# A paired recurrence with repeated values, unsplit early projections and no GpSimd in an RWKV and cross-attention block

## The diff under test

- GpSimd does one memset. The low part of a weight is made by VectorE, the high part by ScalarE, a whole unit (1024 columns) at a time.
- The recurrence goes in 32 pairs of steps. The values are stored to a buffer in HBM, and one DMA for each pair, issued by ScalarE into a ring of 4, reads two rows back, repeated over the 16 partitions of each head. VectorE does the inflow of a pair in one instruction, two scans, and the multiply by r.
- The projections of the first layer, and the keys and values of heads 0 to 15, are float32 products of the raw weights and inputs, with no split. Heads 0 to 2 are made before the recurrence, 3 to 11 and three quarters of the gate projection in it, 12 to 15 behind the norms that follow.
- Keys and values of heads 18 to 22 and 26 to 31 are made in halves of six matmuls spread over fifteen heads of each attention; 16, 17 and 23 to 25 in the turns. All have a home of their own.
- Scores, probabilities and context are float32, unsplit. The turns have dummy matmuls (`keep_clock`).

```diff
-KV_TURN = (([], [], [], [10], [11, 12]), ([], [21], [], [22], [23]), ([], [], [], [], []))
-KEY_AT = {0: 13} | {2 * u - 26: u for u in range(14, 21)} | {2 * u - 32: u for u in range(24, HEADS)}
+REP_RING = 4
+NE = 16
+RECUR_HEADS = range(3, 12)
+KV_TURN = (([], [], [], [16], [17]), ([], [23], [], [24], [25]), ([], [], [], [], []))
+MADE_IN = (range(18, 23), range(26, HEADS))
...
-    def split_low(pool, kind, number):
-        for n in SPLIT_AT.get((kind, number), ()):
-            for piece in range(2):
-                pool.wait_ge(w_hi[piece], n + 1)
-                nc.gpsimd.tensor_tensor(w_piece(n, 1, piece), raw_piece(n, piece), w_piece(n, 0, piece).bitcast(F32),
-                                        ALU.subtract).then_inc(w_lo, 1)
+    def split_high(act, kind, number):
+        for n in HIGH_AT.get((kind, number), ()):
             wait_raw(act, n)
+            nc.scalar.activation(w_high[n % RING][:, :], raw[n % RING][:, :], ACT.Copy).then_inc(w_hi, 1)
+
+    def split_low(dve, kind, number):
+        for n in LOW_AT.get((kind, number), ()):
+            dve.wait_ge(w_hi, n + 1)
+            nc.vector.tensor_tensor(w_low[n % RING][:, :], raw[n % RING][:, :], w_high[n % RING][:, :].bitcast(F32),
+                                    ALU.subtract).then_inc(w_lo, 1)
...
+    def early_key(pe, u, ctx, c):
...
+        off = (u % 2) * E + c * P
+        mm = nc.tensor.matmul(K_B, early(unit)[:, off:off + P], ctx[:, c, :], start=c == 0, stop=c == C - 1)
...
     def gpsimd(pool):
         nc.gpsimd.memset(zeros[:, :, :], 0.0).then_inc(zero_ready, 1)
-        for n in range(NT):
-            pool.wait_ge(scanned, n + 1)
-            nc.gpsimd.tensor_tensor(state(n), state(n), r_t[:, n // RS, :], ALU.mult).then_inc(weighted, 1)
...
+        def store_values(part, first, last):
+            act.wait_ge(proj_out, C + last)
+            nc.scalar.dma_start(v_home[first:last, :, :].rearrange("c p t -> p c t"), v_t[:, first:last, :]
+                                ).then_inc(v_stored[part], 16)
+
+        def repeat_values(p):
+            c, q = divmod(p, PC)
+            if p >= REP_RING:
+                act.wait_ge(inflow_ready, p - REP_RING + 1)
+            if p in (0, PC):
+                act.wait_ge(v_stored[c], 16)
+            rows = v_home[c, :, :].rearrange("(h j) t -> h (j t)", j=RS)[:, 2 * q * N:2 * q * N + 2 * N]
+            nc.scalar.dma_start(v_rep[p % REP_RING][:, :, :].rearrange("p j t -> p (j t)"),
+                                rows.unsqueeze(1).broadcast_to([CH, RS, 2 * N])
+                                ).then_inc(v_repeated[p % REP_RING], 16)
...
+        def inflow_pair(p):
+            c = p // PC
+            dve.wait_ge(first_set, p // 2 + 1)
+            dve.wait_ge(v_repeated[p % REP_RING], 16 * (p // REP_RING + 1))
+            nc.vector.tensor_tensor(pair_of(inflow, p)[:, :, :, 1:L],
+                                    seqs(k_t, c)[:, :, 0:L - 1].unsqueeze(1).broadcast_to([P, 2, GB, L - 1]),
+                                    v_rep[p % REP_RING][:, :, :].rearrange("p j (b t) -> p j b t", b=GB)[:, :, :, 0:L - 1], ALU.mult
+                                    ).then_inc(inflow_ready, 1)
...
+        def weigh_pair(p):
+            dve.wait_ge(scanned, p + 1)
+            nc.vector.tensor_tensor(pair_of(states, p), pair_of(states, p), both(r_t[:, p // PC, :]), ALU.mult
+                                    ).then_inc(weighted, 1)
...
+        for p in range(AHEAD, NP + 2):
+            if p < NP:
+                inflow_pair(p)
+            if AHEAD <= p - 1 < NP:
+                scan_pair(p - 1)
+            if p - 2 >= AHEAD:
+                weigh_pair(p - 2)
...
-                sel = sel_v[:, n % RS, :]
-                nc.tensor.matmul(SPREAD_B[n % 4], sel, v_s[0][:, n // RS, :], start=True, stop=False)
-                nc.tensor.matmul(SPREAD_B[n % 4], sel, v_s[1][:, n // RS, :], start=False, stop=True).then_inc(v_spread, 1)
+        for p in range(NP + READ_LAG):
+            if p < NP:
+                for n in range(RECUR_PRODUCTS[p], RECUR_PRODUCTS[p + 1]):
+                    early_product(n)
...
         def head(g):
-            query_low(g)
             if g % H:
-                prob_low(g - 1)
+                s.split_low(dve, "head", g - 1)
             maximum(g)
-            s.split_high_dve(dve, "head", g)
-            if g % H:
-                add_context(g - 1)
             normalise(g)
```

More of the change, by code:

```diff
@@ new lines, with whole, spread_halves @@
+NE = 16
+PRE_SLOTS = 12
+RECUR_HEADS = range(3, 12)
+KV_TURN = (([], [], [], [16], [17]), ([], [23], [], [24], [25]), ([], [], [], [], []))
+MADE_IN = (range(18, 23), range(26, HEADS))
+def whole(heads):
+    return [(kind, u, half) for u in heads for kind in "kv" for half in range(2)]
+def spread_halves():
+    at = {}
+    for a, heads in enumerate(MADE_IN):
+        halves = whole(heads)
+        hosts = range(a * H + a, a * H + H - 1)
+        for n, g in enumerate(hosts):
+            at[g] = halves[len(halves) * n // len(hosts):len(halves) * (n + 1) // len(hosts)]
+    return at
@@ new lines @@
+HALVES_AT = spread_halves()
+EARLY = ([(("k", 0), 3, 0), (("v", 0), 3, 1), (("k", 1), 9, 0)] + [(("r", W_V, half), 6, half) for half in range(2)]
+         + [(("v", 1), 9, 1)] + [(("r", n, half), slot, half) for n, slot in ((W_K, 5), (W_R, 7), (W_G, 8)) for half in range(2)]
+         + [((kind, pair), pair - 2, half) for pair in range(2, 5) for half, kind in enumerate("kv")]
+         + [(("r", W_O, half), 4, half) for half in range(2)]
+         + [(("k", 5), 3, 0), (("v", 5), 3, 1)]
+         + [(("r", n, half), slot, half) for n, slot in ((W_FR, 6), (W_FK, 5), (W_FV, 7)) for half in range(2)]
+         + [(("k", 6), 8, 0), (("v", 6), 8, 1), (("k", 7), 9, 0), (("v", 7), 9, 1)])
@@ L74, in weight_steps @@
+FIRST_EARLY = 2 * RING
+SLOT_LOADS = [sum(slot == i and half == 1 for _, slot, half in EARLY) for i in range(RING)]
+def weight_steps():
+    steps = [((name, 0), []) for name in ("recur", "group", "wo", "norm2", "fk", "fr", "fv")]
     for a in range(ATT):
-        steps.append((("turn", a), sum(KV_TURN[a], []), sum(KV_TURN[a], []), None))
+        steps.append((("turn", a), whole(sum(KV_TURN[a], []))))
         for g in range(a * H, a * H + H):
-            steps.append((("head", g), [KEY_AT[g]] if g in KEY_AT else [], [VALUE_AT[g]] if g in VALUE_AT else [], None))
@@ L78, in weight_steps @@
-    steps.append((("turn", ATT), [], [], None))
-    return steps + [(("mlp", j), [], [], None) for j in range(FC)]
+            steps.append((("head", g), HALVES_AT.get(g, [])))
+    steps.append((("turn", ATT), []))
+    return steps + [(("mlp", j), []) for j in range(FC)]
 STEPS = weight_steps()
@@ L88, in weight_units @@
     first, last = {}, {}
-    for n, ((kind, number), keys, values, r) in enumerate(STEPS):
+    for n, ((kind, number), halves) in enumerate(STEPS):
         used = []
@@ L94, in weight_units @@
             used.append(("mlp", number))
[L95 to L98, removed]
+        used += [(kv, u // 2) for kv, u, _ in halves]
         for unit in used:
@@ L127, in split_steps, with halves_made, heads_done @@
             step = max(step, min(free + late, first - 1), free)
[L128 to L141, removed]
+        assert step <= first - (unit[0] in ("qo", "mlp"))
+        high.setdefault(STEPS[step][0], []).append(n)
+        low.setdefault(STEPS[step][0], []).append(n)
+    return high, low
+HIGH_AT, LOW_AT = split_steps()
+def halves_made(number):
+    return STEPS[STEP_AT[("head", number)]][1]
+def heads_done(kind, number):
+    return [u for kv, u, half in halves_made(number) if kv == kind and half == 1]
 def weights_and_keys(nc, sb, sem, psum, w_in):
@@ L240, in split_high_act @@
-    def split_high_act(act, kind, number):
-        for n in SPLIT_AT.get((kind, number), ()):
-            wait_raw(act, n)
[L243 to L248, removed]
+    early_home = [whole, raw]
+    early_sem = [early_loaded, raw_loaded]
@@ new lines, in weights_and_keys, with early, wait_early, wait_user @@
+    early_at = {unit: (slot, half, 1 + (n >= FIRST_EARLY))
+                for n, (unit, slot, half) in enumerate(EARLY)}
+    def early(unit):
+        slot, half, _ = early_at[unit]
+        return early_home[half][slot][:, :]
+    def wait_early(pe, unit):
+        slot, half, times = early_at[unit]
+        pe.wait_ge(early_sem[half][slot], 16 * times)
+    def wait_user(eng, unit):
+        kind, m = unit[0:2]
+        if kind == "r":
+            eng.wait_ge(*r_used[m])
+        elif kind == "qo":
+            eng.wait_ge(o_mm, m + 1)
+        elif kind == "k":
+            eng.wait_ge(k_mm, 2 * m + 2)
+        elif kind == "v":
+            eng.wait_ge(v_mm, 2 * m + 2)
+        else:
+            eng.wait_ge(f2_mm, m + 1)
@@ new lines, in load_early, with wait_raw, load_unit @@
+    def load_early(sp, n):
+        unit, slot, half = EARLY[n]
+        if n >= FIRST_EARLY:
```

(159 more changed lines are left out.)

761 lines of the change are left out of this document (295 added, 466 removed).

## What the kernel has to compute

```python
xk, xw, xv, xr, xg = (xm[:, :, j] for j in range(5))          # mixes of x and its shift
w = jnp.exp(-jnp.exp(time_decay + jnp.tanh(xw @ td_w1) @ td_w2)).reshape(b, l, h, s_)
r, k, v = xr @ Wr.T, xk @ Wk.T, xv @ Wv.T
g = jax.nn.silu(xg @ Wg.T)
def step(s, rkvw):
    r_t, k_t, v_t, w_t = rkvw
    a = k_t[..., :, None] * v_t[..., None, :]
    out = jnp.einsum('bhi,bhij->bhj', r_t, u * a + s)
    s = a + w_t[..., :, None] * s
    return (s, out)
x1 = x + group_norm(out) * g @ Wo.T
x2 = x1 + sigmoid(xr2 @ Wfr.T) * (square(relu(xk2 @ Wfk.T)) @ Wfv.T)
# second layer, twice, then the MLP
qh, kh, vh = h @ wq + bq, kv_in @ wk + bk, kv_in @ wv + bv    # kh, vh with one more row
weights = softmax(einsum('bqhk,bthk->bhqt', qh, kh) / scale)
x = res + einsum('bhqt,bthk->bqhk', weights, vh) @ wo + bo
x = x + gelu(h @ w_fc1 + b_fc1) @ w_fc2 + b_fc2
```

## Baseline

| | before |
|---|---|
| measured, median of 3 (us) | 579.95 (575.36 to 580.87) |
| profiled execution, span of its slowest core (us) | 576.8 |
| spans of the 8 cores (us) | 561.5 to 576.8 |
| TensorE busy | 494.9 us, 86%, 3194 matmuls |
| VectorE busy | 414.1 us, 72% |
| ScalarE busy | 233.6 us, 41% |
| GpSimd busy | 309.5 us, 54% |
| granted TensorE clock, slowest core | 0.920 |
| DMA | 56.35 MB, mean 98 GB/s |
| chain that ended last | TensorE 55%, VectorE 28%, issue 10%, ScalarE 5% |

### One profiled run, no edit

How to read it: one execution, slowest core, us unless ns; L and a number is a source line. 1 busy time by engine, 2 the same in 40 slices (tenths; PEclk the granted TensorE clock), 3 DMA queues, 4 the chain that set the end, 5 groups by cost and what they waited for, 6 DMA issues and landing times.

```text
span 576.8 us, 8852 instructions; the slowest of 8 cores (561.5 to 576.8 us)
## 1 busy us (share of the span) xinstructions
PE 494.9 (86%) x3194; PEld 436.7 (76%) x3194; DVE 414.1 (72%) x789; ACT 233.6 (41%) x633; POOL 309.5 (54%) x261
## 2 busy tenths in 40 slices
PE   7799866777779977798799999797999999877996
PEld 5469854555557866797798989786989899757996
DVE  4697989999967679855567677755576776527773
ACT  3634600000026332534455555534555555425541
POOL 0184945555535837820557575770375756214992
PEclk9759979999998978898899999988899999957999
DMA  8942410000003324242234334242043342421501
GB/s 228 338 140 74 149 70 1 1 1 0 1 1 109 110 77 143 74 147 73 74 110 147 111 127 147 93 147 74 32 151 114 121 149 95 145 74 35 184 2 38
DMA packets 16363, 56.35 MB, mean 98 GB/s; under 512 B 2112, under 2 KB 2496, under 8 KB 16192
## 3 DMA queue, kind: packets, MB, share of 16 engines
q1 hardware_dynamic: 16320, 55.78, 28.7%
HBM read 55.25 MB, written 0.52 MB: 97 GB/s over the span
## 4 chain that ended last, share of the span: by engine, by line
PE 55%; DVE 28%; issue 10%; ACT 5%; DMA 1%; POOL 1%; DVEq 0%; SPq 0%; ACTq 0%
PE psum L1362 12%; PE psum L1303 8%; PE psum L344 7%; PE psum L326 6%; DVE w_hi L248 5%; PE psum L1316 4%; DVE r_inflow L767 4%; PE psum L868 4%; DVE a_neg_max L1193 2%; PE psum L1333 2%; PE psum L897 2%; DVE r_in_lo L676 1%; PE psum L341 1%; PE psum L1389 1%; PE psum L1394 1%
## 5 line engine op out<-in xcount | busy, mean ns | idle before, releaser
L237 POOL TENSOR_TENSOR w_lo<-raw,w_hi 128x512 fp32r<-128x512 f32 x192 | 262.4, 1397 | 212.0 <-ACT w_hi L243 195.4
L248 DVE CAST w_hi<-raw 128x512 fp32r<-128x512 f32 x96 | 73.2, 793 | 2.2 <-DMA raw<-in_weights 2.2
L1303 PE MATMUL psum<-a_h_hi,w_hi 128*128 128x256 f32 x192 | 56.3, 293 | 7.4 <-DVE a_h_lo L251 7.2
L1362 PE MATMUL psum<-a_c_hi,w_hi 128*128 128x256 f32 x192 | 57.8, 301 | 2.4 <-DVE a_c_lo L255 2.3
L243 ACT ACTIVATE w_hi<-raw 128x512 fp32r<-128x512 f32 x96 | 55.6, 622 | 1.5 <-DMA raw<-in_weights 1.5
L1303 PE MATMUL psum<-a_h_hi,w_lo 128*128 128x256 f32 x192 | 55.3, 288 | 0.0
L1362 PE MATMUL psum<-a_c_hi,w_lo 128*128 128x256 f32 x192 | 55.2, 287 | 0.0
L1303 PE MATMUL psum<-a_h_lo,w_hi 128*128 128x256 f32 x192 | 55.2, 287 | 0.0
L1362 PE MATMUL psum<-a_c_lo,w_hi 128*128 128x256 f32 x192 | 55.1, 287 | 0.0
L1303 PEld LDWEIGHTS psum<-a_h_hi,w_hi 128*128 128x128 f32 x192 | 37.6, 196 | 9.1 <-issue 6.4
L1362 PEld LDWEIGHTS psum<-a_c_hi,w_hi 128*128 128x128 f32 x192 | 37.4, 195 | 5.9 <-issue 3.5
(11 more groups left out here) (189 smaller groups left out, 1409.3 us busy)
## 6 DMA issues: line engine op xcount, KB each, us to landing
raw<-in_weights SPq DMA_DIRECT2D x96, 512.0 KB, 3.5
r_sel_r<-in_sel_r SPq DMA_DIRECT2D x1, 1024.0 KB, 19.5
x<-in_x SPq DMA_DIRECT2D x1, 512.0 KB, 4.8
r_m<-in_sel_v SPq DMA_DIRECT2D x1, 512.0 KB, 6.7
r_k_t<-in_sel_v SPq DMA_DIRECT2D x1, 512.0 KB, 8.3
r_gate<-in_ctx SPq DMA_DIRECT2D x1, 512.0 KB, 11.6
out<-x SPq DMA_DIRECT2D x2, 256.0 KB, 2.1
r_mix<-in_mix SPq DMA_DIRECT2D x1, 320.0 KB, 4.8
```

The costliest lines, as they stand in the source:

```text
L237: nc.gpsimd.tensor_tensor(w_piece(n, 1, piece), raw_piece(n, piece), w_piece(n, 0, piece).bitcast(F32), ALU.subtract).then_inc(w_lo, 1)
L248: nc.vector.tensor_copy(w_piece(n, 0, 1), raw_piece(n, 1)).then_inc(w_hi[1], 1)
L1303: mm = nc.tensor.matmul(dst, wp[a][:, off + c * P:off + c * P + P], src[b][:, c, :], start=c == 0 and i == 0, stop=c == C - 1 and i == len ...
L1362: mm = nc.tensor.matmul(out_bank(c), wp[a][:, PIECE + c * P:PIECE + c * P + P], src[b][:, :], start=False, stop=last and c % 2 == 1 and i ...
```

## Timing with the edit

The edit saved 15.5% of the run time.

The changed kernel took 487.91 us, the median of its runs, against 579.31 us for the kernel before in the same job: 0.8445 of it, 95% interval 0.8387 to 0.8504, 91 us less. The profiled execution took 485.43 us; its slowest core spanned 483.5 us. (One of the four runs, 521.75 us, is left out of the ratio, since four of its cores had a granted clock of 0.84 to 0.89 instead of 0.98.)

The account below looks back on a forecast made before the run. It took a long dependent chain to bound the kernel until the attention, then TensorE. Gains of 7 + 10 + 30 + 25 + 6 = 78 us from 579.95 gave about 502 us, 482 to 527 for 8 in 10.

Parts of the forecast that it names:

- Start: Before the recurrence: unsplit products cost more, but splitting steps and three quarters of the gate projection leave the chain; 10 us less.
- Recurrence: The 32 pairs of steps: VectorE takes GpSimd's multiply, about 2.5 us a pair, 80 us instead of 87, 7 us less.
- late values: In the recurrence: 5.8 us per pair's 256 KB beside weight loads, 186 us not 80, kernel about 608; slower by over 1%: 0.03.
- TensorE's work there: In the recurrence: 72 products for nine heads' keys and values, 32 us, plus 64 reads, 28 us; just under VectorE.
- Recurrence to attention: Between recurrence and attention, 87 us before: fewer heads made there and fewer splits, 15 us each, 30 us less.
- Six fewer heads: Between recurrence and attention: ten heads at about 3 us split become four at 3.6, 15 us less.
- no splitting of inputs: Between recurrence and attention: input splits, GpSimd's lows and the slowdown they cause leave the norms' chains, another 15 us less.
- Heads: The 32 attention heads: scores, context and fewer keys take TensorE from 6 to about 5.2 us each, 25 us less.
- the chain through maximum and exponent: In each attention head: the loop score, maximum, exponent, transpose, output binds at about 5.2 us.
- Turns: The turns: fewer keys and a kept clock give 6 us.

## Afterwards

### Why the prediction was right, and which of its steps missed

The main cause of the 91 us: behind the recurrence the kernel is bound mostly by TensorE, and the change takes work from it there. The largest part that a run isolates comes from moving the keys and values of nine heads into the recurrence, where TensorE was idle in part (62.8 us busy of 88.3 before, 83.7 of 97.4 after). With these nine heads made in a block behind the recurrence the kernel took 518.85 us, 29 to 31 us more (it took 487.9 where it was first measured, and on the chip of the experiments 490.1 without its last dummy matmuls). The second cause is that GpSimd no longer works beside VectorE: with only the low parts of the weights given back to GpSimd the kernel took 503.87 us, 14 to 16 us more. No run takes the rest apart, the unsplit products and the smaller number of heads among it. It is some 45 us if the two simply add; the counts of the trace account for the heads' share of it, below.

The forecast was 502 us (482 to 527), by a sum of 78 us of gains; 91 came. Part of that nearness is luck: the recurrence came out 12 us worse than forecast, and the heads and turns 19 us better. Point by point:

- **Start, 10 us off.** It was 11.4 (75.5 to 64.1 us up to the first inflow). No run tests what made it.
- **Recurrence, 87 to 80 us.** This step failed: it got longer, by 4.6 us up to its last scan (85.8 to 90.4), and by 5.9 up to its last term (87.8 to 93.8). What had been put at nothing was the waits. VectorE's own work in it was 80.3 us, as forecast, though by two errors that cancel: a pair took 2.37 us instead of 2.5, 76 us for 32, and the 14 other instructions there, eight for the present step's term and six on the sums, add some 5 us. On top of these 80.3 us it waited 9.7 us for repeated values, median of the cores (11.3 on the slowest). That they come late because weight loads share the DMA engines with them is shown by the run with the last twelve weight loads held back: the waits between 70 and 96 us were 1.1 us instead of 8.4 and came back with the loads, 5.6 us between 96 and 125 us, and the store of 128 KB of values landed in 1.8 to 3.3 us instead of 6.5 to 7.9. The prediction named late values as the way to lose the whole gain; they came in a mild form. Of the 9.7 us, 5 go away when the nine heads and their loads leave the recurrence (85.3 us without them). TensorE's work there had been put at 60 us, and it was busy for 83.7, three quarters of the gate projection among it; it still didn't set the time.
- **Recurrence to attention, 30 us off.** It was 30.6 from the last scan (87.6 to 57.0), and 32.0 from the last term. Of its reasons one is tested: GpSimd by itself is 5.8 us of it (62.8 us with the low parts on GpSimd). Six fewer heads and no splitting of inputs were not taken apart. What remains is TensorE, 52.71 us busy of the 53.6 behind the recurrence's last term.
- **Heads, 6 to 5.2 us each, 25 us off.** The 5.2 was right (77.8 us for 15 distances from one row maximum to the next). The 6 was mis-sized: 97.1 and 94.9 us for 15 distances are 6.5 and 6.3 us, so the gain was 34 us. The stretch of 60 us it was read from holds nine distances, not ten, and the slowest heads lie outside it. For the first attention an account by counts comes out: three heads fewer are 75 matmuls at 0.117 us, 8.8 us; score and context went from 1.18 us (318.80 to 319.98) to 0.81 us (247.34 to 248.15) in each of 16 heads, 5.9 us; GpSimd's share is 4.6 us (82.4 us with the low parts on GpSimd). Together 19.3, as measured. For the second, with two heads fewer, the same account gives 5.9, 5.9 and 4.3, 16 us against 15.0 measured. That the chain through maximum and exponent binds was half right: with 0.47 us of filler in each head, a head of 5.11 us (one half of a key or value beside it) grew by 0.04, one of 5.51 us (two halves) by 0.48, and one of 5.55 us, in which ScalarE and VectorE split two weight units, by 0.01. The chain sets a floor of 5.1 us; above it stands TensorE's work in the 15 heads with two halves, and the splitting of weights in some others.
- **Turns, 6 us off by fewer keys and a kept clock.** Mis-sized, 16 us with the last stretch, and its reasons hold little: without the dummy matmuls that keep the clock in the last turn the kernel took 490.12 us and the last stretch no more than 1 us longer, and only the first turn has a head's keys and values fewer (25 matmuls, an estimate of 2.9 us at 0.117 us each). By the trace the last turn is shorter by its chain: from the last row maximum to the centring it took 15.6 us before (498.65 to 514.29) and 11.5 after (411.85 to 423.32), with two sums, a bias and a split between context and output gone. That was read, not tried.

### What to carry to other kernels

When one engine binds a late stage, look for work that doesn't depend on the stage before and for the stretch in which that engine is idle; moving 32 to 35 us of matmuls, and their weight loads, into a stage held by VectorE cost that stage 5 us. Before giving GpSimd work with operands in SBUF, price what it does to VectorE's short instructions on the critical chain, not only what it takes off VectorE's busy time. And get a loop's period from the starts of one repeated instruction, not from a round window.

### What the runs showed of the hardware

Which of VectorE's instructions GpSimd slows depends on their operands. Groups of instructions on VectorE, kernel before, 200 to 245 us (busy us, mean ns):

```profile
L248 DVE CAST w_hi<-raw 128x512 fp32r<-128x512 f32 x8 | 9.4, 1238 | 0.0
L670 DVE SCALAR_TENSOR_TENSOR r_m<-r_sx,r_vec,r_xc 128x256 f32<-128x256 f32 x8 | 7.7, 968 | 0.1
L676 DVE TENSOR_TENSOR r_v_lo<-r_r_t,r_v_hi 128x256 fp32r<-128x256 f32 x4 | 5.7, 1493 | 0.0
...
L251 DVE SCALAR_TENSOR_TENSOR k_lo<-psum,k_bias,k_hi 128x256 fp32r<-128x256 f32 x4 | 1.9, 482 | 2.9 <-ACT k_hi L290 2.8
```

Kernel after, 165 to 215 us:

```profile
L729 DVE SCALAR_TENSOR_TENSOR r_m<-r_sx,r_vec,r_xc 128x256 f32<-128x256 f32 x8 | 3.5, 481 | 0.1
```

The mean of 968 ns mixes two kinds, as the timeline of the kernel before shows. GpSimd's low parts run up to 229.7 us:

```profile
221.18 8.52 POOL L237 TENSOR_TENSOR w_lo<-raw,w_hi 128x512 fp32r<-128x512 f32 x6
221.42 1.51 DVE L248 CAST w_hi<-raw 128x512 fp32r<-128x512 f32 x1
...
227.07 1.49 DVE L670 SCALAR_TENSOR_TENSOR r_m<-r_sx,r_vec,r_xc 128x256 f32<-128x256 f32 x1
...
229.90 0.47 DVE L670 SCALAR_TENSOR_TENSOR r_m<-r_sx,r_vec,r_xc 128x256 f32<-128x256 f32 x1
```

Of the eight with two operands in SBUF, the four beside GpSimd took 1.37 to 1.49 us and the four without it 0.47 to 0.49. The one that reads PSUM and one SBUF operand took 0.48 us even beside it (two of its four ran so). The slowed ones took about as long as one of GpSimd's instructions (1397 ns each, over the whole trace). The Trainium skill, page "SBUF — State Buffer", section "Who interferes with whom", has the rule: a VectorE instruction with two SBUF inputs contends with a GpSimd instruction that reads SBUF, and one with at most one SBUF input doesn't, outside the modes in which VectorE uses both of its ports. By that rule, the trace agrees. The cast, with a single SBUF input, took 1.51 us beside GpSimd and 0.42 without (medians of 52 and of 39), so the exception matters here. Not each overlap costs that much: another instruction with two SBUF operands, `a_c_lo<-a_g,a_c_hi`, took from 0.43 to 1.46 us beside GpSimd.

Not expected: a store is slow to land when the DMA engines are full. The first 128 KB of values took 7.3 us to land, where the DMA share was 0.88 (40 to 60 us), and ScalarE, whose queue waits for it in order, stood idle for 10.2 us in front of K's outputs. With twelve weight loads held back until the recurrence, it landed in 1.8 to 3.3 us, ScalarE stood idle for 6.5 us there, and the first inflow came 1.8 us sooner. Giving K's outputs first didn't help (496.8 us): the repeated values, then issued later, set the start.
